# Selective scan of a four-block network: another order for the scan's preparatory work, its loop on the matmul engine, and the entry of attention

### What does this kernel compute?

```python
delta = jax.nn.softplus(dts + dt_b[:, None, :, None])     # step sizes, 4 directions
A = -jnp.exp(A_logs)
def step(h, inp):                                         # along the 256 tokens of an image
    dt, bt, ct, ut = inp
    h = jnp.exp(dt[..., None] * A) * h + (dt * ut)[..., None] * bt[:, None, :]
    return (h, jnp.einsum('bdn,bn->bd', h, ct))
...
ys = jax.vmap(_selective_scan)(xs, delta, A, Bst, Cst, Ds)
y = ys.sum(0)
y = y * jax.nn.silu(z)
return y @ out_proj_w
```

### What was edited?

The rest of the step sizes of direction 1 moves from ahead of the loop into it, as do the matmuls and ScalarE steps of directions 2 and 3, the reversal of the input, and the input weighted with D. The polynomial of direction 0 takes its square from ScalarE, and its subtraction moves from GpSimd to VectorE. In the loop VectorE issues product i, then scan i; TensorE issues step sizes and input of the same pair i+1, the input behind product i. Matmuls with zeros that are added into bank 6 are put into the loop. The last pair is multiplied with C and summed by images. At the entry of attention, queries and keys of image 0 are issued between the turns of the last expert outputs, the first scores are masked in two halves around the normed rows, and the addition of the projection's bias moves behind the second pair of heads.

```diff
 WARM_NORM = 17
-BOUNDED_AT = {4: 2, 11: 3}
-LOST_AT = {7: 2, 14: 3}
-LOG_AT = {7: 2, 14: 3}
-LOG1P_AT = {8: 2, 15: 3}
-SMALL_LOG_AT = {0: 1, 8: 2, 15: 3}
-DELTA_LOG_AT = {1: 1, 9: 2, 16: 3}
-DELTA_AT = {2: 1, 10: 2, 17: 3}
-DELTA_U_AT = {12: 2, 19: 3}
+DTS_AT = {2: 2, 10: 3}
+PREPARED_AT = {3: 2, 11: 3}
+BC_AT, BC_COPY_AT = (4, 5), (5, 6)
+BOUNDED_AT = {5: 2, 13: 3}
+LOST_AT = {2: 1, 8: 2, 16: 3}
+LOG_AT = {2: 1, 8: 2, 16: 3}
+LOG1P_AT = {3: 1, 9: 2, 17: 3}
+SMALL_LOG_AT = {3: 1, 9: 2, 17: 3}
+DELTA_LOG_AT = {4: 1, 11: 2, 19: 3}
+DELTA_AT = {5: 1, 12: 2, 20: 3}
+DELTA_U_AT = {13: 2, 21: 3}
 MASK_AT = [9, 10, 16, 17, 18] + list(range(20, 31))
...
-            lost(pool, 0)
-            lost(pool, 1)
-            log1p(pool, 1)
...
-            for k in range(DIRS):
+            def prepared(k):
                 act.wait_ge(dts_ps, k + 1)
-                act.activation(dd[:, k, 1], bank(k), ACT.Abs, bias=col("dt_b", k)).then_inc(abs_ready, 1)
+                act.activation(dd[:, k, 1], delta_bank(k), ACT.Abs, bias=col("dt_b", k)).then_inc(abs_ready, 1)
                 act.wait_ge(abs_ready, k + 1)
                 act.activation(z_[k], dd[:, k, 1], ACT.Exp, scale=-1.0).then_inc(z_ready, 1)
-                act.activation(dd[:, k, 0], bank(k), ACT.Relu, bias=col("dt_b", k)).then_inc(relu_ready, 1)
-                if k == 0:
-                    log_of(0)
-                    act.wait_ge(zeroed, 2)
-                    act.activation(log_at[:], log_from[:], ACT.Ln, bias=1.0).then_inc(log_at_ready, 1)
-                if k == 1:
-                    act.wait_ge(prep_ps, 1)
-                    act.activation(aexp[:], bank(4)[:, 0:64], ACT.Exp).then_inc(aexp_ready, 1)
-                    bc_copy(0)
-                    act.wait_ge(aexp_ready, 1)
-                    act.activation(aneg[:], aexp[:], ACT.Copy, scale=-1.0).then_inc(aneg_ready, 1)
-                    act.wait_ge(rev_ps, 1)
-                    act.activation(u[:, 1], bank(5), ACT.Copy).then_inc(u_back_ready, 1)
-                if k == 2:
-                    decays(0)
-            bc_copy(1)
-            log_of(1)
+                act.activation(dd[:, k, 0], delta_bank(k), ACT.Relu, bias=col("dt_b", k)).then_inc(relu_ready, 1)
+            prepared(0)
+            log_of(0)
+            act.wait_ge(zeroed, 2)
+            act.activation(log_at[:], log_from[:], ACT.Ln, bias=1.0).then_inc(log_at_ready, 1)
             act.wait_ge(half_c1_set, 1)
-            square(1)
-            act.activation(grid(u[:, 3]), columns_first(u[:, 1]), ACT.Copy).then_inc(u_back_ready, 1)
-            for i in range(1, PAIRS):
+            square(0)
+            act.wait_ge(prep_ps, 1)
+            act.activation(aexp[:], bank(4)[:, 0:64], ACT.Exp).then_inc(aexp_ready, 1)
+            bc_copy(0)
+            act.wait_ge(aexp_ready, 1)
+            act.activation(aneg[:], aexp[:], ACT.Copy, scale=-1.0).then_inc(aneg_ready, 1)
+            prepared(1)
+            for i in range(PAIRS):
                 k, ii = divmod(i, PAIRS_PER_DIR)
                 decays(i)
+                if i == 0:
+                    bc_copy(1)
+                if i == 1:
+                    act.wait_ge(rev_ps, 1)
+                    act.activation(u[:, 1], bank(7), ACT.Copy).then_inc(u_back_ready, 1)
                 if i in LOG_AT:
                     log_of(LOG_AT[i])
                     square(LOG_AT[i])
-                if k < DIRS - 1 and ii in (3, 5):
-                    bc_copy(2 * (k + 1) + (ii == 5))
+                if i in PREPARED_AT:
+                    prepared(PREPARED_AT[i])
+                if i == 4:
+                    act.wait_ge(u_back_ready, 1)
+                    act.activation(grid(u[:, 3]), columns_first(u[:, 1]), ACT.Copy).then_inc(u_back_ready, 1)
+                if k < DIRS - 1 and ii in BC_COPY_AT:
+                    bc_copy(2 * (k + 1) + BC_COPY_AT.index(ii))
...
             pe.wait_ge(fdt_sb, 1)
             def dts(k):
-                pe.matmul(bank(k), w_fdt[:, k], u[:, 0 if k < 2 else 2], start=True, stop=True).then_inc(dts_ps, 1)
+                if k >= 2:
+                    pe.wait_ge(bc_sb, 2 * k - 2)
+                    pe.wait_ge(u_back_ready, 1)
+                    pe.wait_ge(u_ready, 1)
+                pe.matmul(delta_bank(k), w_fdt[:, k], u[:, 0 if k < 2 else 2], start=True, stop=True).then_inc(dts_ps, 1)
             def bc_mm(q):
                 if q:
                     pe.wait_ge(bc_sb, q)
+                if q in (2, 4):
+                    pe.wait_ge(relu_ready, q // 2 + 2)
                 pe.matmul(bank(7), w_bc[:, q // 2, q % 2], u[:, 0 if q < 4 else 2], start=True, stop=True).then_inc(bc_ps, 1)
             dts(0)
             dts(1)
-            got("c32")
-            pe.matmul(bank(5), anti, u[:, 0], start=True, stop=True).then_inc(rev_ps, 1)
             got("w_bc")
             bc_mm(0)
-            pe.wait_ge(u_ready, 1)
-            pe.wait_ge(zs_ready, 1)
-            dts(2)
-            dts(3)
-            pe.wait_ge(diag_ready, 1)
-            for a in range(2):
-                pe.matmul(bank(6), d_mix[:, a], u[:, 2 * a], start=(a == 0), stop=False, skip_group_check=True)
-            bc_mm(1)
+            def mixed_input():
+                pe.wait_ge(diag_ready, 1)
+                pe.wait_ge(u_ready, 1)
+                pe.wait_ge(relu_ready, 2)
+                for a in range(2):
+                    pe.matmul(bank(6), d_mix[:, a], u[:, 2 * a], start=(a == 0), stop=False, skip_group_check=True)
+            def reversed_input():
+                pe.wait_ge(bc_sb, 2)
+                pe.matmul(bank(7), anti, u[:, 0], start=True, stop=True).then_inc(rev_ps, 1)
...
             def spread_ahead(i):
                 delta_known(i, 0)
-                if i + 1 < PAIRS:
-                    delta_known(i + 1, 1)
-                    pe.wait_ge(mul_done, i + 1)
-                if i == 1:
-                    pe.wait_ge(first_cols_zero, 2)
-                else:
-                    pe.wait_ge(scan_done, i - 1)
+                delta_known(i, 1)
+                pe.wait_ge(scan_done, i - 1)
                 spread_delta(i)
-                if i + 1 < PAIRS:
-                    spread_input(i + 1)
+                pe.wait_ge(mul_done, i)
+                spread_input(i)
             def sum_states(q):
                 for i in (2 * q, 2 * q + 1):
-                    if i < PAIRS - HC_ON_DVE:
-                        pe.wait_ge(hc_done, i + 1)
-                    else:
-                        pe.wait_ge(hc_last, i + 1 - (PAIRS - HC_ON_DVE))
+                    if i == PAIRS - 1:
+                        continue
+                    pe.wait_ge(hc_done, i + 1)
                     for s, (g, m) in enumerate(pair_tiles[i]):
                         last = pe.matmul(ps[32 * g:32 * g + 32, 6, :], state_sum[:, m], hc[:, i % HC_SLOTS, s],
                                          start=False, stop=(q == PAIRS // 2 - 1), skip_group_check=True)
+                if q < PAIRS // 2 - 1:
+                    last.then_inc(sum_done, 1)
+            def sum_last():
+                i = PAIRS - 1
+                for im in range(IMAGES):
+                    pe.wait_ge(hc_last, im + 1)
+                    for s, (g, m) in enumerate(pair_tiles[i]):
+                        last = pe.matmul(img(ps[32 * g:32 * g + 32, 6, :], im), state_sum[:, m], img(hc[:, i % HC_SLOTS, s], im),
+                                         start=False, stop=True, skip_group_check=True)
                 last.then_inc(sum_done, 1)
+            def add_zeros(n):
+                for _ in range(n):
+                    pe.matmul(bank(6), idle[:, 0:P], idle[:], start=False, stop=False, skip_group_check=True)
             got("spread")
             pe.wait_ge(aexp_ready, 1)
             keep_warm(4, 4)
-            pe.wait_ge(first_cols_zero, 1)
+            bc_mm(1)
+            pe.wait_ge(first_cols_zero, 2)
             delta_known(0, 0)
             spread_delta(0)
             delta_known(0, 1)
-            pe.wait_ge(u_back_ready, 1)
             spread_input(0)
+            spread_delta(1)
+            pe.wait_ge(relu_ready, 2)
+            keep_warm(4, 6)
             pe.wait_ge(mul_done, 1)
             spread_input(1)
-            got("c16")
+            got("c16", "c32")
             for i in range(PAIRS):
                 k, ii = divmod(i, PAIRS_PER_DIR)
-                if i + 1 < PAIRS:
+                makes_bc = k < DIRS - 1 and ii in BC_AT
+                if 0 < i < PAIRS - 1:
                     spread_ahead(i + 1)
-                if i >= 3 and i % 2:
+                if i == 0:
+                    reversed_input()
+                if i == 1:
+                    mixed_input()
+                if i in DTS_AT:
+                    dts(DTS_AT[i])
+                if i >= 3 and i % 2 and i != PAIRS - 3:
                     sum_states((i - 3) // 2)
-                if k < DIRS - 1 and ii in (2, 4):
-                    bc_mm(2 * (k + 1) + (ii == 4))
```

(137 more changed lines are left out.)

### What does the profiler show before the change?

The page is one execution under the profiler, slowest core; times in us unless marked ns, Lnnn a source line. Parts: engine busy times, 40 slices in busy tenths (PEclk is TensorE's granted clock), DMA queues, the critical chain, the costliest instruction groups (busy, mean ns, idle before and its releaser), DMA issues.

```text
span 325.8 us, 4767 instructions
## 1 busy us (share of the span) xinstructions
PE 266.4 (82%) x1632; PEld 131.7 (40%) x1632; DVE 248.3 (76%) x654; ACT 151.9 (47%) x339; POOL 129.3 (40%) x97
## 2 busy tenths in 40 slices
PE   8989577568556878978889967999999998999973
PEld 4333111111111223411345545776555754565641
DVE  2308799999999998899677586665668647698856
ACT  2048734434443341337065727877573175634331
POOL 4002366688788898588340004451000000101102
PEclk9999558977985895659999999999999999999998
DMA  6990000000000000000400000000000000000000
GB/s 205 349 382 5 0 2 1 0 0 3 0 0 0 1 2 0 0 0 3 184 9 2 0 3 1 2 2 1 2 0 0 3 1 2 0 3 0 2 8 8
DMA packets 5290, 9.67 MB, mean 30 GB/s; under 512 B 2722, under 2 KB 3426, under 8 KB 5011
## 3 DMA queue, kind: packets, MB, share of 16 engines
q1 hardware_dynamic: 5266, 9.37, 8.0%
HBM read 9.24 MB, written 0.13 MB: 29 GB/s over the span
## 4 chain that ended last, share of the span: by engine, by line
PE 47%; DVE 34%; issue 10%; ACT 4%; POOL 3%; POOLq 0%; DVEq 0%; ACTq 0%
DVE arena L1414 13%; PE ps L918 6%; PE ps L903 5%; PE ps L817 5%; DVE arena L1401 4%; PE ps L709 3%; PE ps L847 3%; DVE x L1542 3%; PE ps L748 3%; PE ps L1071 2%; DVE arena L1763 2%; PE ps L715 2%; PE ps L933 2%; PE ps L1058 2%; DVE arena L1542 1%
## 5 line engine op out<-in xcount | busy, mean ns | idle before, releaser
L456 POOL TENSOR_TENSOR arena<-arena 128x1024 f32<-128x1024 f32 x31 | 77.0, 2484 | 26.2 <-DVE arena L1414 23.9
L817 PE MATMUL ps<-arena 32*128 32x510 f32 x128 | 49.7, 861 | 33.5 <-DVE arena L1401 31.7
L1414 DVE TENSOR_TENSOR_SCAN arena<-ps,arena 128x1024 f32<-128x1024 f32 x32 | 73.0, 2282 | 0.1
L540 ACT ACTIVATE ps<-ps,aneg 128x510 f32<-128x510 f32 x64 | 39.5, 656 | 71.4 <-PE ps L817 71.4
L823 PE MATMUL ps<-arena 32*128 32x512 f32 x128 | 50.7, 880 | 1.3 <-DVE arena L1401 1.3
L420 POOL TENSOR_TENSOR rstd<-ve,mhalf 128x2 f32<-128x2 f32 (+1 forms) x14 | 10.4, 742 | 100.3 <-DVE ve L1278 94.1
L1401 DVE TENSOR_TENSOR arena<-ps,arena 128x1024 f32<-128x1024 f32 x32 | 38.9, 1217 | 6.1 <-PE ps L823 5.8
L817 PEld LDWEIGHTS ps<-arena 32*128 32x128 f32 x128 | 12.6, 237 | 65.5 <-DVE arena L1401 46.3
L585 ACT ACTIVATE arena<-ps,cols 128x256 f32<-128x256 f32 x64 | 25.5, 473 | 13.5 <-PE ps L905 12.9
L847 PE MATMUL ps<-arena,c 128*32 128x512 f32 x128 | 24.9, 794 | 1.3 <-POOL arena L456 1.2
L1542 DVE SCALAR_TENSOR_TENSOR x<-ps,ww,x 128x64 f32<-128x64 f32 x86 | 17.9, 277 | 9.0 <-PE ps L933 8.9
(11 more groups left out here) (217 smaller groups left out, 522.5 us busy)
## 6 DMA issues: line engine op xcount, KB each, us to landing
arena<-in_w SPq DMA_DIRECT2D x5, 512.0 KB, 5.3
bias<-in_rpb SPq DMA_DIRECT2D x1, 1408.0 KB, 7.4
w<-in_w SPq DMA_DIRECT2D x2, 512.0 KB, 5.2
arena<-in_w SPq DMA_DIRECT2D x1, 1024.0 KB, 10.5
arena<-in_w_conv SPq DMA_DIRECT2D x1, 576.0 KB, 3.9
c<-in_c SPq DMA_DIRECT2D x1, 512.0 KB, 4.1
w_bc<-in_w_bc SPq DMA_DIRECT2D x1, 512.0 KB, 5.5
arena<-in_spread SPq DMA_DIRECT2D x1, 256.0 KB, 5.6
```

Of the source, the lines that this page charges most:

```text
L456: pool.tensor_tensor(hc[:, i % HC_SLOTS], states[i % 4], c_all, ALU.mult).then_inc(hc_done, 1)
L540: act.activation(a, a, ACT.Exp, scale=aneg[:, q:q + 1]).then_inc(exp_done, 1)
L817: pe.matmul(dst, spread[rows_, m], src, start=True, stop=True).then_inc(dspread, 1)
L1414: dve.tensor_tensor_scan(h, decay_banks(i).rearrange("p s l -> p (s l)"), h, 0.0, ALU.mult, ALU.add).then_inc(scan_done, 1)
```

### How fast was the old version?

| what | value |
|---|---|
| time, median of 2 | 328.39 us |
| the profiled execution: its own time, its span | 327.58 us, 325.8 us |
| busy: PE, DVE, ACT, POOL | 266.4, 248.3, 151.9, 129.3 us |
| 32 scans (L1414), 32 products (L1401), both DVE | 73.0, 38.9 us |
| 31 products with C (L456, POOL) | 77.0 us |
| stretch 32.5 to 60.0 us: DVE busy, granted PE clock | 25.27 of 27.5 us, 0.69 |
| stretch 60 to 90 us | 29.96 of 30 us, 0.83 |
| stretch 90 to 120 us | 29.89 of 30 us, 0.77 |
| stretch 120 to 155 us | 31.97 of 35 us, 0.71 |
| stretch 155 to 185 us | 20.09 of 30 us, 1.00 |

### What happened to the run time?

New time over old: 1.0496, so slower.

The changed kernel takes 349.28 us (median of 11 executions, 340.49 to 358.76) beside 327.46 us before; the ratio is 1.0496 with a 95% interval of 1.042 to 1.0572. It is slower by 5%; the two medians stand 6.7% apart.

The account below looks back on a forecast made before the run. The prediction took VectorE to bound the kernel between 32.5 and 155 us. Its terms: 328.4 - 2.4 - 4 + 3.2 - 2.5 = 322.7 us; it said 322.5 us, range 315 to 330.

Parts of the forecast that it names:

- the late stall: VectorE's 2.18 us wait for TensorE near 131 us and small neighbours would go as zeros keep the clock higher: -4 us.
- TensorE's pace of 3.5 to 3.9 us a pair: Loop: step sizes, input, half a sum and zeros on TensorE, 3.5 to 3.9 us a pair; no loss at full clock.
- the way to the other side: TensorE's loop clock halves, bounding several pairs at over 5 us: about 336 us; chance 0.14 for slower by over 2%.
- The price of product then scan: In the loop each scan must wait for its product's end: 0.1 us for each of 32 pairs, +3.2 us.
- The start: Before the loop's first scans: 2.18 us idle goes, 1.5 us gained on step sizes, 1.3 us fill returns; together -2.4 us.
- The tail and attention's entry: After the loop: the tail by images and attention's entry, estimated at -2.5 us together.

### Why was the prediction wrong?

The main cause of the 5% is that the change puts one behind the other what TensorE did side by side, in a loop whose clock falls to half. Even pairs of tiles stand on row groups 0 and 1 of the array (32 rows each), odd pairs on 2 and 3. Before, the step sizes of pair i+1 and the input of pair i+2 were issued together and ran at once on different row groups; now step sizes and input of the same pair follow each other on the same two. At half clock the two take 3.71 us, before 2.02, and with the sum over the states and the bias matmuls a pair takes 5.5 to 7.4 us where VectorE needs 3.4. With that order of TensorE and VectorE put back alone, and all other parts of the change left in, the kernel took 327.29 us, and the ratio to the kernel before fell from 1.0512 to 1.0055 (interval 0.9988 to 1.0122). In the profiles VectorE's waits for TensorE in the loop fell from 13.8 to 3.4 us.

Two limits of this. Putting the order back also undoes the new order of product and scan on VectorE, about 3 us, and with it the mean granted clock was higher (0.960 against 0.926), so the whole gain is not shown to be matmul time. And the separate spreading hurts together with the clock: with at most one filling operation of VectorE between two scans, zeros beside the bias matmuls and the spreading still separate, the two executions with a mean clock of 0.987 and 0.991 took 322.13 and 325.52 us, the two with 0.945 took 338.2.

Point by point, by the profiles of one execution of either kernel (span 340.8 against 325.8 us, the loop 142.1 against 122.5):

- The step that failed is the late stall. The prediction said that the matmuls with zeros in the loop would keep the clock higher and that the stall near 131 us and its small neighbours would go, -4 us. So much was not there to gain: those waits were 2.18 + 0.29 + 0.36 = 2.8 us. The zeros did help the clock, but mainly between 90 and 120 us (1.00, before 0.77). It fell at the same place in the program, beside the bias matmuls that had no zeros (0.69 between 120 and 155 us, before 0.71), and since a pair now cost TensorE nearly twice the spreading time, the waits grew: with those of the first stretch at half clock they are 0.73 + 2.72 + 3.82 + 1.95 + 3.82 + 0.74 = 13.8 us. That is +11.0 us instead of -4.
- Its estimate that TensorE's pace of 3.5 to 3.9 us a pair would cost nothing at full clock held: between 72 and 132 us, at 1.00, VectorE was busy 59.42 of 60 us. (Its own terms, with six zeros, go up to 4.2.) The prediction named a fall to half clock with a pair of over 5 us, at 336 us, as the way to the other side, and put 0.14 on slower. That chance was too low, since the kernel before already ran its loop at a granted clock of 0.69 to 0.83, and 336 us was too little.
- A term was missing. Three filling operations (work on the step sizes that VectorE does between scans) that used to take 0.4 to 0.7 us take 2.57, 2.83 and 2.83 us, +6.5 us. Each is the second one behind a scan, by when GpSimd's product with C has begun (GpSimd's timeline of the changed kernel: start, us):

```profile
38.60 2.44 POOL L461 TENSOR_TENSOR arena<-arena 128x1024 f32<-128x1024 f32 x1 [1.03 <-DVE arena L1452]
```

It runs to 41.04 us; the filling operation issued at 38.75 ends at 41.32. The Trainium skill, "GPSIMD Engine Reference", Specifications, says that GpSimd shares its way into SBUF with VectorE and contends with VectorE's instructions in a two-port mode or with two SBUF inputs; the trace agrees for the two operations of 2.83 us, which read two SBUF inputs, and shows the wait lasting for the rest of GpSimd's instruction; which mode the first, with one input, ran in no row shows. With the old order put back, allowing only one filling operation between scans brought 327.29 to 322.6 us (the kernel before stood at 326.95 and 327.63 us beside them); about 1 us of that came from three operations moved ahead of the loop. The long filling operations also had a part in the early waits: the first of them held up a product for which TensorE stood idle for 2.50 us, and the clock fell right behind; in the profile with the filling operations spread out and the new order kept it stayed at 1.00 up to 120 us.
- The price of product then scan was about right: from a product's start to the next instruction's start, waits left out, the 32 products took 40.0 us, before 37.0. That is 2.9 us by the rows; 3.2 was predicted.
- The start came out about right too: the first product is 1.0 us earlier (1.5 was estimated for it), the 2.18 us in which VectorE stood idle for the second input are gone, and 1.2 us of fill moved into the loop, together -2.0 us; -2.4 was predicted.
- The tail and attention's entry gave -3.6 us (170.8 to 167.1 us after the last scan); -2.5 was predicted.

The sum by profiles: -2.0 for the start, +11.0 for the waits on TensorE, +2.9 for product then scan, +6.5 for waits on GpSimd and -3.6 after the loop make 14.8 of the 15.0 us between the spans; the rest is spread over small operations.

What stays open is why the clock falls where it does in one execution and not in the next: with zeros beside the bias matmuls and spread filling, two of four executions still had a mean of 0.945. The old order made the time steadier as well: 326.96 to 327.7 us with it alone, 320.51 to 325.16 us with the spread filling besides, while the new order with spread filling took 323.79 to 343.12 us.

### What carries over to other kernels?

Before a reordering, ask which matmuls share the array. Here two that ran on different row groups at once cost the time of one, and regrouping them by pair put them on the same row groups, one behind the other, which cost little while the clock was full and much when it was at half. A pace that just fits at full clock is no margin in a loop that the profile before shows at half clock; sum the stage at the clock that its rows grant, and count the waits that a term is to remove before giving it a size. And put VectorE's fill where GpSimd isn't in the middle of an instruction: here the first operation behind the scan went free, the second waited for 2.2 us.

### What did the runs show of the hardware?

TensorE can be busy throughout by the profile and stay at half clock. In the changed kernel, by stretches (PE, PEld, DVE, ACT and POOL busy us, then the granted clock, DMA share, GB/s):

```profile
44.00:68.00 24.00, 24.00 (x55) 6.28 (x55) 20.41 (x15) 7.79 (x12) 13.43 (x7) 0.51 0.00 0
72.00:132.00 60.00, 58.22 (x261) 17.59 (x257) 59.42 (x42) 26.28 (x43) 48.20 (x28) 1.00 0.00 1
136.00:156.00 20.00, 20.00 (x64) 9.37 (x60) 10.30 (x7) 3.71 (x6) 10.53 (x8) 0.50 0.00 1
```

It was busy 24.00 of 24 us at 0.51 and 20.00 of 20 us at 0.50; without the zeros in the loop it was busy 49.59 of 50 us at 0.50. The Trainium skill, "TensorE: Matmul & The Clock Gate", The HAM clock gate, has it that the default state is throttled and that activity releases the throttle; in these stretches the busy column was full and the clock stayed at half, and the measurement decides. In the profile of the changed kernel the clock came back inside the six zeros that started at 155.16 us: they took 2.45 us, and the step sizes behind them 1.12 us again. That the zeros brought it back isn't shown: with the filling operations spread out, six zeros at 136.34 us took 2.74 us, and the step sizes behind them 2.07 us, still at half clock.

The Trainium skill, "TensorEngine Tiling (Array Packing)", Key Properties, says that tiles of the array work independently; the kernel before agrees, with four matmuls on 32 rows each, on four row groups, in 1.07 us, while the changed kernel's two and two on the same two row groups take 1.91.

In the changed kernel a scan, which reads what the product right before it wrote, starts 1.23 to 1.26 us behind the product's start. In the kernel before, where it reads an older product, it starts 1.11 to 1.16 us behind in 24 of 31 pairs and 1.23 or 1.24 in the others. The dependence between neighbours on VectorE is the likely reason for the 0.1 us; no run separates it.
